# Attention heads taken in pairs, probabilities scaled on GpSimd, and unread 16-bit matmuls in TensorE's gaps, in a four-layer graph transformer kernel

## The chip, the cores and the metric

One core of one Trainium2 chip. The metric is the device time of one launch in microseconds (us). The kernel has no inner repetition: one launch computes the whole network once. TensorE (PE in the profile), VectorE (DVE), ScalarE (ACT), GpSimd (POOL) and SyncE (SP, which issues the transfers) each run a program of their own and meet at semaphores.

## The reference, cut to what matters

256 nodes with 768 features pass through four layers. Each layer adds to x the sum of a graph part and a mixing part of the normalised x, then a feed-forward or attention part of the newly normalised x.

```python
for each layer:
    xn = layernorm(x)
    x = x + gnn(xn, edges) + mix(xn)
    x = x + ffn(layernorm(x))

# three of the ffn parts hold a softmax attention over 12 heads of 64
attn = softmax((q * 64 ** -0.5) @ k.T, axis=-1)      # per head 256 x 256
o = attn @ v                                          # layer 2: times a gate per node and head
# the mix part of layer 3, again 12 heads
A = (q * 64 ** -0.5) @ k.T
numerator = 1.0 + A + 0.5 * A * A
attn = numerator / numerator.sum(axis=-1, keepdims=True)
out = attn @ v
# the graph part of layer 3, 12 heads: softmax over each node's incoming edges
e = leaky_relu(a1[src] + a2[dst]); alpha = exp(e - max) / sum; agg = alpha @ ft
```

Layers are counted 0 to 3. The softmax attentions are those of layers 1, 2 and 3, called att1, att2 and att3 below; layer 2's q and k go through a normalisation per head first. 

## The kernel before, in words

**Tiling.** The 256 nodes are two row tiles of 128 partitions (NT = 2, N = 256), the 768 features six chunks of 128 (KC = 6), and 12 heads of 64 (H = 12, DH = 64). An activation lies either by tokens (`tok`, nodes on partitions) or by features (`fea`, features on partitions, so that two heads share a chunk: the even one on partitions 0 to 63, the odd one on 64 to 127). `ToFeatures` (L561, transposes at L576) turns the first into the second. PSUM is eight banks of 128 x 512 float32. A float32 matmul runs as two passes, and the trace counts each as a matmul of its own.

**Stages and lanes.** The network is written as stages, each with one generator per engine (`t` TensorE, `v` VectorE, `a` ScalarE, `p` GpSimd, `s` SyncE). A lane is a list of stages with a share of the banks. Some lanes run side by side: in each layer the graph part and the mix part (the segments graph and mix, graph1 and mix1, ...) share the engines, and then a lane called main runs alone with all banks. Where two lanes meet, `side_by_side` (L251) writes each engine's program by always taking the next step of the lane whose clock is behind, and a lane's clock moves on by the numbers that the generators yield; a stage's `time` is the sum of its yields. So `time` decides the order in which two lanes' instructions stand on an engine, and nothing else. Every engine takes its instructions in that order. Waits on semaphores (`wait_ge`) do the rest: `fill` waits until a bank's previous user has been drained, `Stage.after` holds what a stage's first matmul waits for.

**Softmax attention** (`SoftmaxAttention`, L1616, in the lanes main1, main2, main3, alone on the engines). Twelve heads in a software pipeline of H + 3 iterations. In iteration i, TensorE multiplies the scores of head i (L1647: two matmuls with 64 rows, one per row tile, into one bank), turns the probabilities of head i - 2 (L1657, four transposes), and multiplies head i - 3 with the values (L1666: two matmuls that make 128 output rows, of which 64 are this head's). VectorE takes the row maximum out of the bank (L1676), multiplies it by minus the scale (L1678), inverts the row sums (L1683; in att2 times the gates, L1685), scales the probabilities (L1688, two instructions), and copies the turned ones out of the bank (L1695). ScalarE does the exponential with the scale and the row maximum (L1706, two per head, each followed by a read of its row sum) and copies the head's 64 rows out (L1714).

**Polynomial attention** (`PolynomialAttention`, lane mix3) runs beside `EdgeSoftmax` (lane graph3), which is the graph part's softmax for 12 heads. Per head: scores with 64 rows (L2138), a square on ScalarE (L2161), plus one on VectorE (L2169), the product with the values (L2147) and with ones for the sums (L2150), then the inverse and the product on VectorE (L2176 and L2177, both on 64 partitions). EdgeSoftmax takes one head per iteration: TensorE L1974 and L1983, ScalarE L2030 and L2036, and nine lines of VectorE from L1996 to L2018.

**LayerNorm** (L677) ends with VectorE's L707, waits in its middle for GpSimd's power (L647), and has no TensorE work. `next_norm` (layers 1 to 3) and `join` (where graph and mix part have been added) are a LayerNorm and a ToFeatures. `LinearFeatures` and `LinearTokens` with `parts` split float32 weights and activations into two halves each and multiply three times (L338 to L340); the weights' low half comes from GpSimd (`SplitPanel`, L293), the activation's from VectorE (`SplitActivation`, L331). L498 and L423 are linear layers without the split. In the Softmax attentions' surroundings: q, k and v linears before, one output projection (L498) behind.

What the change and the prediction's steps touch in main2 is the order of the linears there:

```python
for dst_, name, at in ((3, "l2_qb", 0), (4, "l2_kb", 2), (5, "l2_vb", 4)):
    lin = LinearTokens(S, k, [(PANELS["l2_qkv"] + at, later_parts)], 2, ...)
    if dst_ < 5:
        normed2.append(HeadNorm(S, k, tok(dst_), tok(6), small_g, after=[lin.done]))
```

HeadNorm is VectorE work (L2269, L2271, L2276 and others) with one power on GpSimd.

## Time and profile before

| | us |
|---|---|
| median of 3 runs | 1761.48 (1756.56 to 1763.17) |
| the profiled execution | 1761.01 |
| its span in the trace | 1759.2 |
| TensorE busy | 1515.9 (86%) |
| TensorE weight loads busy | 1129.2 (64%) |
| VectorE busy | 987.0 (56%) |
| ScalarE busy | 501.6 (29%) |
| GpSimd busy | 521.8 (30%) |
| mean granted TensorE clock | 0.908 |

The span is the time between the first and the last instruction in the trace; 1.8 us lie around it. The granted clock is what the chip lets TensorE run at: 1.0 is full speed (2.4 GHz), 0.5 half of it (1.2 GHz), and a figure between is a stretch with some of each. DMA engines move 181.7 MB, almost all weight panels.

### The profile page before, as it was taken

Reading aid. Unit: us, or ns where it says so; the run is one execution under the profiler, and the core shown is the slowest. Engines: PE = TensorE matmul, PEld = TensorE weight load, DVE = VectorE, ACT = ScalarE, POOL = GpSimd, SP = SyncE. Lnnn points to the kernel's source line nnn. Section 1 sums busy time; section 2 is a strip of 40 time slices with the busy share of each in tenths; the row PEclk is TensorE's granted clock in tenths of the full one; section 3 lists DMA queues with packets and bytes.
Section 4 is the critical chain, followed back from the end, with each engine's and each line's share of the span. In section 5 each row is a group of like instructions: output and inputs, shape, how many; then the busy total and the mean of one; then the engine's idle time right before and its main releaser. Section 6 shows DMA issues by size and latency. Waiting matters only on the chain. (4 is left out here: it accounts for less than half of the span.)

```text
span 1759.2 us, 16715 instructions
## 1 busy us (share of the span) xinstructions
PE 1515.9 (86%) x6491; PEld 1129.2 (64%) x6495; DVE 987.0 (56%) x1570; ACT 501.6 (29%) x899; POOL 521.8 (30%) x158
## 2 busy tenths in 40 slices
PE   6999987879988899799897779889967887788798
PEld 3576544556757666699767577556657566456675
DVE  5623879971037898544436436533366746785325
ACT  0005774530038765245100123001121301221112
POOL 0002866850027797358100050000026000001320
PEclk9999996889999999899897789989968889779899
DMA  4424312414334353631430340134051014102300
GB/s 168 161 99 143 99 38 70 144 55 143 153 109 125 92 170 130 263 135 54 180 120 24 113 143 23 54 145 169 17 235 36 1 39 179 63 1 94 124 0 19
DMA packets 30462, 181.71 MB, mean 103 GB/s; under 512 B 4640, under 2 KB 5152, under 8 KB 13736
## 3 DMA queue, kind: packets, MB, share of 16 engines
q1 hardware_dynamic: 30384, 180.64, 28.5%
q8 instruction: 52, 0.85, 0.2%
q14 instruction: 26, 0.21, 0.0%
HBM read 167.25 MB, written 0.79 MB: 96 GB/s over the span
## 5 line engine op out<-in xcount | busy, mean ns | idle before, releaser
L498 PE MATMUL bank<-panel,arena 128*128 128x384 f32 x1392 | 472.8, 492 | 7.4 <-ACT arena L2496 2.6
L1078 POOL TENSOR_TENSOR arena<-arena 128x1536 f32<-128x1536 f32 (+1 forms) x96 | 322.9, 3388 | 274.1 <-ACT arena L1048 273.7
L498 PEld LDWEIGHTS bank<-panel,arena 128*128 128x128 f32 x1392 | 265.0, 192 | 180.1 <-issue 6.2
L423 PE MATMUL bank<-arena,panel 128*128 128x256 f32 x1116 | 262.0, 384 | 20.9 <-ACT arena L2496 14.2
L423 PEld LDWEIGHTS bank<-arena,panel 128*128 128x128 f32 x1116 | 212.9, 193 | 58.8 <-issue 14.1
L1048 ACT ACTIVATE arena<-bank 128x512 f32<-128x512 f32 x384 | 202.2, 604 | 125.8 <-PE bank L1011 79.8
L1096 DVE TENSOR_REDUCE arena<-arena 128x32 f32<-128x2048 f32 x96 | 219.4, 2286 | 4.3 <-POOL arena L1078 1.1
L647 POOL TENSOR_TENSOR small_g<-small_g,exponents 128x2 f32<-128x2 f32 (+1 forms) x12 | 15.3, 1276 | 643.1 <-DVE small_g L703 631.9
L1011 PE MATMUL bank<-gate_pairs,gate_stack 128*128 128x512 f32 x384 | 164.3, 520 | 33.9 <-ACT arena L1048 30.0
L1011 PEld LDWEIGHTS bank<-gate_pairs,gate_stack 128*128 128x128 f32 x384 | 77.6, 206 | 81.6 <-ACT arena L1048 39.2
L2460 DVE COPY arena<-bank 128x384 f32<-128x384 f32 x52 | 28.7, 557 | 168.1 <-PE bank L498 168.0
L293 POOL TENSOR_TENSOR later_weight_low<-panel,later_weight_high 128x2304 fp32r<-128x2304 f32 x18 | 93.9, 5226 | 76.9 <-ACT later_weight_high L289 70.7
L1114 DVE TENSOR_TENSOR arena<-arena,bank 128x512 f32<-128x512 f32 (+1 forms) x96 | 71.9, 749 | 67.1 <-ACT arena L1048 66.3
L2496 ACT ACTIVATE arena<-bank,cols 128x256 f32<-128x256 f32 x51 | 22.4, 473 | 290.8 <-PE bank L2634 203.7
L576 PE MATMUL bank<-ident,arena 128*128 128x128 f32 x156 | 34.7, 389 | 67.7 <-DVE arena L707 65.2
L293 POOL TENSOR_TENSOR weight_low<-panel,weight_high 128x2304 fp32r<-128x2304 f32 x16 | 83.8, 5243 | 28.4 <-ACT weight_high L289 27.0
L289 ACT ACTIVATE later_weight_high<-panel 128x2304 fp32r<-128x2304 f32 x18 | 37.9, 2124 | 152.2 <-PE bank L340 52.0
L576 PEld LDWEIGHTS bank<-ident,arena 128*128 128x128 f32 x156 | 27.8, 203 | 75.5 <-DVE arena L707 69.9
L2030 ACT ACTIVATE arena<-bank,small_g 128x256 f32<-128x256 f32 x28 | 11.8, 471 | 200.5 <-PE bank L1974 154.7
L1706 ACT ACTIVATE arena<-bank,small_m 128x256 f32<-128x256 f32 x72 | 33.4, 470 | 108.5 <-DVE small_m L1678 108.5
L2489 DVE TENSOR_TENSOR arena<-bank,arena 128x384 f32<-128x384 f32 x40 | 22.0, 555 | 75.1 <-PE bank L498 54.9
L338 PE MATMUL bank<-later_weight_high,later_input_high 128*128 128x384 f32 x120 | 43.0, 359 | 15.7 <-issue 11.6
(353 smaller groups left out, 2419.9 us busy)
## 6 DMA issues: line engine op xcount, KB each, us to landing
panel<-in_panels SPq DMA_DIRECT2D x128, 1152.0 KB, 6.1
row_pair<-in_rows SPq DMA_DIRECT2D x15, 384.0 KB, 8.6
row<-in_rows SPq DMA_DIRECT2D x12, 384.0 KB, 5.6
gate_stack<-node_high SPq DMA_DIRECT2D x16, 192.0 KB, 2.8
gate_stack<-node_low SPq DMA_DIRECT2D x16, 192.0 KB, 3.2
gate_stack<-query_high SPq DMA_DIRECT2D x32, 96.0 KB, 2.2
gate_stack<-query_low SPq DMA_DIRECT2D x32, 96.0 KB, 2.2
arena<-in_x SPq DMA_DIRECT2D x2, 768.0 KB, 5.5
```

What stands on the lines that cost most here:

```text
L289: act.activation(self.high, self.load.ap, ACT.Copy).then_inc(*self.high_ready.by)
L293: pool.tensor_tensor(self.low, self.load.ap, self.high, ALU.subtract).then_inc(*self.ready.by)
L338: pe.matmul(ps, still[0], moving[0], start=start, stop=False)
L423: mm = pe.matmul(ps, w[:, c, o * P:(o + 1) * P], x[:, c, :], start=start, stop=stop)
L498: mm = pe.matmul(ps, x[:, c, t * P:(t + 1) * P], w[:, c, :], start=start, stop=stop)
L576: mm = pe.transpose(tile.ps[:, t * P:(t + 1) * P], self.x[:, t, c * P:(c + 1) * P], self.k.ident)
L1011: pe.matmul(tile.ps, self.stacks[b % 2][:, h, c * P:(c + 1) * P], self.pairs[:, n * 512:(n + 1) * 512], start=True, stop=True).then_inc(*t ...
L1048: act.activation(z[:, n * NB // 2:(n + 1) * NB // 2, h * LH:(h + 1) * LH], tile.ps.rearrange("p (n l) -> p n l", l=LH), ACT.Sigmoid).then_ ...
L1078: pool.tensor_tensor(z, z, q, ALU.mult).then_inc(*self.multiplied[i].by)
L1096: dve.tensor_reduce(self.out[:, c, b * NB:(b + 1) * NB], z, AX.X, ALU.add).then_inc(*self.summed[i].by)
L1114: self.lane.step("V", dve, dve.tensor_tensor(z, z, q, ALU.mult))
L1706: ins = act.activation(self.probs[i % 3][:, t, :], self.score[i].ps[:, t * N:(t + 1) * N], ACT.Exp, bias=self.nmax[:, i, t:t + 1], scale=s ...
```

## The change

1. `SoftmaxAttention` takes two heads at a time on TensorE. The scores of heads h and h + 1 (rows 0 to 63 and 64 to 127 of the array) are issued alternately into two banks; the products with the values are 64 columns wide each, go to the partitions 0 to 63 and 64 to 127 of one bank, and are issued alternately too; ScalarE copies both heads at once. Per head TensorE's value product has 64 output rows instead of 128.
2. The scale goes into q beforehand: `plus_col_scaled` (att1, att3) in the drain of the q linear, and for att2 one VectorE instruction on the two columns of the norm's weights. The row maximum is negated where it is taken (`negate=True`), so the separate multiplication is gone. The scaling of the probabilities moves from VectorE (two instructions) to GpSimd (one of 128 x 512 with the row sums' inverse as a broadcast operand).
3. There are four buffers for probabilities and four for turned ones (three and two before); the pipeline is H + 6 iterations long.
4. `PolynomialAttention` likewise takes pairs: scores in row halves, products and sums in column halves of one bank, one inverse and one product per pair on 128 partitions, four numerator buffers, and `time` 35.0 instead of 41.6.
5. `KeepWarm` is new: n bfloat16 matmuls of 128 x 512 from constants into a bank that nobody reads. It stands in eleven places: n = 18 behind the LayerNorm of each `next_norm` (three times) and of the first `join`, 26 behind that of the two later joins and of the norm n2 in main1, 36 behind the norms at the head of main1, 30 ahead of q1 (main1), 30 ahead of the second linear of main2 (`l2_kb`), and 24 ahead of `c3T` in main3.

The core of the diff (of rewritten bodies only the new lines stand here, the old ones stand in the code above):

```diff
     def t(self, pe):
+        for i in range(H + 6):
+            if i < H and i % 2 == 0:
+                c, pair = i // 2, (self.score[i], self.score[i + 1])
+                for tile in pair:
+                    fill(pe, tile)
+                for t in range(NT):
+                    for tile, r in zip(pair, (0, DH)):
+                        mm = pe.matmul(tile.ps[:, t * N:(t + 1) * N], self.qT[r:r + DH, c, t * P:(t + 1) * P],
+                                       self.kT[r:r + DH, c, :], start=True, stop=True)
+                        if t == NT - 1:
+                            mm.then_inc(*tile.filled.by)
+            if i % 2 == 0 and 0 <= i - 6 < H:
+                h = i - 6
+                tile = self.out[h]
                 fill(pe, tile)
+                pe.wait_ge(*self.turn[h + 1].drained.at)
+                for m in range(NT):
+                    for j, r in ((h, 0), (h + 1, DH)):
+                        mm = pe.matmul(tile.ps[r:r + DH, 0:N], self.value[:, m, j * DH:(j + 1) * DH],
+                                       self.turned[j % 4][:, m, :], start=(m == 0), stop=(m == NT - 1))
                 mm.then_inc(*tile.filled.by)
+            if 0 <= i - 3 < H:
+                h = i - 3
                 tile = self.turn[h]
                 fill(pe, tile)
                 pe.wait_ge(*self.normed[h].at)
                 for m in range(NT):
                     for t in range(NT):
                         mm = pe.transpose(tile.ps[:, m * N + t * P:m * N + (t + 1) * P],
+                                          self.probs[h % 4][:, t, m * P:(m + 1) * P], self.k.ident)
                 mm.then_inc(*tile.filled.by)
+            yield self.time / (H + 6)
...
     def v(self, dve):
+        for i in range(H + 6):
+            if 0 <= i - 4 < H:
+                h = i - 4
+                if h >= 4:
+                    dve.wait_ge(*self.out[(h - 4) // 2 * 2].filled.at)
+                dve.wait_ge(*self.turn[h].filled.at)
+                dve.tensor_copy(self.turned[h % 4], self.turn[h].ps.rearrange("p (m n) -> p m n", m=NT)).then_inc(
+                    *self.turn[h].drained.by)
             if i < H:
                 dve.wait_ge(*self.score[i].filled.at)
+                dve.tensor_reduce(self.nmax[:, i, :], self.score[i].ps.rearrange("p (t n) -> p t n", t=NT),
+                                  AX.X, ALU.max, negate=True).then_inc(*self.maxed[i].by)
             if 0 <= i - 1 < H:
                 h = i - 1
                 dve.wait_ge(*self.score[h].drained.at)
+                ins = dve.reciprocal(self.rsum[:, h, :], self.rsum[:, h, :])
                 if self.gates is not None:
+                    step(ins)
+                    ins = dve.tensor_tensor(self.rsum[:, h, :], self.rsum[:, h, :], self.gates[:, :, h], ALU.mult)
+                ins.then_inc(*self.inverted[h].by)
+    def p(self, pool):
+        for i in range(H + 6):
+            if 0 <= i - 1 < H:
+                h = i - 1
+                probs = self.probs[h % 4]
+                pool.wait_ge(*self.inverted[h].at)
+                pool.tensor_tensor(probs, probs, self.rsum[:, h, :].unsqueeze(2).to_broadcast([P, NT, N]),
+                                   ALU.mult).then_inc(*self.normed[h].by)
+            yield self.time / (H + 6)
...
     def a(self, act):
+        for i in range(H + 6):
             if i < H:
+                if i >= 4:
+                    act.wait_ge(*self.turn[i - 4].filled.at)
                 act.wait_ge(*self.maxed[i].at)
                 for t in range(NT):
+                    ins = act.activation(self.probs[i % 4][:, t, :], self.score[i].ps[:, t * N:(t + 1) * N], ACT.Exp,
+                                         bias=self.nmax[:, i, t:t + 1], accum_out=self.rsum[:, i, t:t + 1])
                 ins.then_inc(*self.score[i].drained.by)
+            if i % 2 == 1 and 0 <= i - 7 < H:
+                h = i - 7
                 act.wait_ge(*self.out[h].filled.at)
+                act.activation(self.outT[:, h // 2, :], self.out[h].ps[:, 0:N],
...
     def t(self, pe):
         wait_all(pe, self.after)
+        for h in range(0, H + 2, 2):
+            if h < H:
+                c, pair = h // 2, (self.score[h], self.score[h + 1])
+                for tile in pair:
+                    fill(pe, tile)
                 for m in range(NT):
+                    for tile, r in zip(pair, (0, DH)):
+                        mm = pe.matmul(tile.ps[:, m * N:(m + 1) * N], self.kT[r:r + DH, c, m * P:(m + 1) * P],
+                                       self.qT[r:r + DH, c, :], start=True, stop=True)
+                        if m == NT - 1:
+                            mm.then_inc(*tile.filled.by)
+                yield 2.0
+            if h >= 2:
+                out = self.out[h - 2]
+                fill(pe, out)
+                pe.wait_ge(*self.raised[h - 1].at)
+                heads = ((h - 2, 0), (h - 1, DH))
                 for m in range(NT):
+                    for j, r in heads:
+                        pe.matmul(out.ps[r:r + DH, 0:N], self.value[:, m, j * DH:(j + 1) * DH],
+                                  self.num[j % 4][:, m, :], start=(m == 0), stop=(m == NT - 1))
                 for m in range(NT):
+                    for j, r in heads:
+                        mm = pe.matmul(out.ps[r:r + DH, N:2 * N], self.k.ones[:, 0:DH], self.num[j % 4][:, m, :],
...
     def v(self, dve):
+        for h in range(0, H + 2, 2):
+            yield 2.0
+            if h < H:
+                for j in (h, h + 1):
+                    num = self.num[j % 4]
+                    dve.wait_ge(*self.score[j].drained.at)
+                    dve.tensor_scalar(num, num, 1.0, None, ALU.add).then_inc(*self.raised[j].by)
+            yield 1.5
+            if h >= 2:
+                out = self.out[h - 2]
+                dve.wait_ge(*out.filled.at)
+                if h >= 4:
+                    dve.wait_ge(*self.out[h - 4].drained.at)
+                self.lane.step("V", dve, dve.reciprocal(self.inv, out.ps[:, N:2 * N]))
+                dve.tensor_tensor(self.outT[:, (h - 2) // 2, :], out.ps[:, 0:N], self.inv,
+                                  ALU.mult).then_inc(*out.drained.by)
+            yield 1.5
...
+class KeepWarm(Stage):
+
+    time = 0.0
+
+    def __init__(self, lane, k, n):
+        super().__init__(lane)
+        self.k, self.n = k, n
+        self.tile = lane.tile()
+        self.tile.drained = self.tile.before.drained
+
+    def t(self, pe):
+        fill(pe, self.tile)
+        still, moving = self.k.ident.bitcast(BF16)[:, 0:P], self.k.iota.bitcast(BF16)
+        for i in range(self.n):
+            mm = pe.matmul(self.tile.ps, still, moving, start=True, stop=True)
+        mm.then_inc(*self.tile.filled.by)
+        yield 0.0
...
+def plus_col_scaled(k, dst, name, factor):
+    return lambda eng, i, ps: eng.tensor_scalar(dst[:, i, :], ps, k.col(name, i), factor, ALU.add, ALU.mult)
...
             n = LayerNorm(S, k, X, XN, eps, small_g, after=after)
             joined_norms.append(n.done)
+            KeepWarm(S, k, 18 if other is None else 26)
             return ToFeatures(S, k, XN, copy(XNT), after=[n.done])
...
+            KeepWarm(S, k, 36)
...
+            KeepWarm(S, k, 30)
+            q1 = LinearFeatures(S, k, [(PANELS["l1_wq"], later_parts)], KC, plus_col_scaled(k, fea(6), "l1_bq", DH ** -0.5), "V",
...
+            scaled_norm = Vector(S, lambda dve, step: dve.tensor_scalar(q_norm, q_norm, DH ** -0.5, None, ALU.mult),
+                                 time=0.5)
+
             normed2 = []
...
                     qkv2 = qkv2 + PanelParts(S, k, [PANELS["l2_qkv"] + i for i in (4, 5)], later_buffers,
                                              low_after=[normed2[0].done]).parts
+                if dst_ == 4:
+                    KeepWarm(S, k, 30)
                 lin = LinearTokens(S, k, [(PANELS["l2_qkv"] + at, later_parts)], 2, plus_row(tok(dst_), r_),
                                    after=[sx2.done], drain_after=[r_], rows=[r_], parts=qkv2[at:at + 2])
                 r_.freed = lin.done
...
             cb3 = Vector(S, combine3, time=4.0, after=[lg3.done])
             comb3T = u(13)[0:EX, 0:N]
+            KeepWarm(S, k, 24)
             c3T = TurnNarrow(S, k, comb3, EX, comb3T, after=[cb3.done])
```

How the change moves instructions on the engines, as they stand in each program (names as in the code; `x8` is a count of equal instructions in a row, and each float32 matmul is one instruction here and two in the trace).

TensorE in att1 before, from the scores' first row on: six score matmuls are three heads, four L1657 are one head's transposes, and two L1666 one head's value product.

```order
L1647 MATMUL bank<-arena 128x256 x6
L1657 MATMUL bank<-ident,arena 128x128 x4
L1647 MATMUL bank<-arena 128x256 x2
L1657 MATMUL bank<-ident,arena 128x128 x4
L1666 MATMUL bank<-arena 128x256 x2
L1647 MATMUL bank<-arena 128x256 x2
L1657 MATMUL bank<-ident,arena 128x128 x4
L1666 MATMUL bank<-arena 128x256 x2
```

The same place now (L1668 are the transposes, L1658 the value product).

```order
L1647 MATMUL bank<-arena 128x256 x8
L1668 MATMUL bank<-ident,arena 128x128 x4
L1647 MATMUL bank<-arena 128x256 x4
L1668 MATMUL bank<-ident,arena 128x128 x8
L1647 MATMUL bank<-arena 128x256 x4
L1658 MATMUL bank<-arena 64x256 x4
L1668 MATMUL bank<-ident,arena 128x128 x8
L1647 MATMUL bank<-arena 128x256 x4
L1658 MATMUL bank<-arena 64x256 x4
```

A round of one head (scores, transposes, product) has become a round of two, and the first value product now stands behind the scores of eight heads, where it stood behind those of four.

TensorE where PolynomialAttention and EdgeSoftmax meet, before: L1974 and L1983 are EdgeSoftmax, the others the polynomial attention.

```order
L2138 MATMUL bank<-arena 128x256 x2
L1974 MATMUL bank<-arena,ones 128x128 x2
L1983 MATMUL bank<-ident,arena 128x128 x4
L2138 MATMUL bank<-arena 128x256 x2
L2147 MATMUL bank<-arena 128x256 x2
L2150 MATMUL bank<-arena,ones 128x256 x2
L1974 MATMUL bank<-arena,ones 128x128 x2
L1983 MATMUL bank<-ident,arena 128x128 x4
```

Now (L1980 and L1989 are EdgeSoftmax; L2146, L2158 and L2162 the polynomial attention's scores, products and sums):

```order
L2146 MATMUL bank<-arena 128x256 x4
L1980 MATMUL bank<-arena,ones 128x128 x2
L1989 MATMUL bank<-ident,arena 128x128 x4
L2146 MATMUL bank<-arena 128x256 x4
L1980 MATMUL bank<-arena,ones 128x128 x2
L1989 MATMUL bank<-ident,arena 128x128 x4
L2158 MATMUL bank<-arena 64x256 x4
L2162 MATMUL bank<-arena,ones 64x256 x4
L1980 MATMUL bank<-arena,ones 128x128 x2
```

Each iteration of EdgeSoftmax stood between the scores of one head and those of the next; now scores and products of a pair alternate with it.

VectorE at the same place, before: one iteration of EdgeSoftmax beside one head.

```order
L2018 TENSOR_SCALAR arena<-arena,small_g 128x256 x2
L2169 TENSOR_SCALAR arena<-arena 128x512
L2176 RECIPROCAL arena<-bank 64x256
L2177 TENSOR_TENSOR arena<-bank,arena 64x256
L1996 TENSOR_SCALAR arena<-ident,small_g 128x128 x2
L2003 SCALAR_TENSOR_TENSOR arena<-arena 128x512
```

Now, from the same point (L2024 and L2002 are EdgeSoftmax's last and first line, L2186, L2193 and L2194 the polynomial attention's):

```order
L2024 TENSOR_SCALAR arena<-arena,small_g 128x256 x2
L2186 TENSOR_SCALAR arena<-arena 128x512 x2
L2193 RECIPROCAL arena<-bank 128x256
L2194 TENSOR_TENSOR arena<-bank,arena 128x256
L2002 TENSOR_SCALAR arena<-ident,small_g 128x128 x2
L2009 SCALAR_TENSOR_TENSOR arena<-arena 128x512
```

Each head's inverse on 64 partitions has become one for a pair on 128, in every second round.

## Rows read from the trace of the kernel before

**Rows 1.** Windows; columns: length, PE, PEld, DVE, ACT, POOL busy (count), granted clock, DMA, GB/s.

```profile
1066.64:1102.49 35.85, 33.32 (x156) 23.90 (x157) 26.11 (x73) 17.50 (x61) 0.00 (x0) 0.95 0.04 12
1372.45:1411.70 39.25, 36.77 (x145) 25.08 (x145) 29.32 (x85) 16.22 (x60) 0.00 (x0) 0.78 0.00 0
1517.23:1598.77 81.54, 68.45 (x285) 51.89 (x285) 58.64 (x103) 19.77 (x39) 0.00 (x0) 0.75 0.10 35
1705.10:1739.04 33.94, 30.95 (x145) 21.38 (x145) 27.38 (x73) 16.22 (x60) 0.00 (x0) 0.95 0.00 1
```

**Rows 2.** Timeline of PE in att1: start, us, line, operands, count, [idle before, releaser].

```profile
1066.64 1.96 PE L1647 MATMUL bank<-arena 64*128 64x256 f32 x12 [0.85 <-DVE arena L2485]
...
1080.40 1.13 PE L1647 MATMUL bank<-arena 64*128 64x256 f32 x4
1081.46 0.66 PE L1657 MATMUL bank<-ident,arena 128*128 128x128 f32 x4
1081.95 1.03 PE L1666 MATMUL bank<-arena 128*128 128x256 f32 x4
```

**Rows 3.** Timeline of DVE in att1, the same round.

```profile
1081.56 0.69 DVE L1676 TENSOR_REDUCE small_m<-bank 128x2 f32<-128x512 f32 x1 [0.30 <-PE bank L1647]
...
1082.56 0.62 DVE L1688 TENSOR_SCALAR arena<-arena,small_m 128x256 f32<-128x256 f32 x2
1083.09 0.68 DVE L1695 COPY arena<-bank 128x512 f32<-128x512 f32 x1
```

**Rows 4.** Groups by line and form: count, busy us, mean ns, idle before and releaser.

```profile
L1078 POOL TENSOR_TENSOR arena<-arena 128x1408 f32<-128x1408 f32 x48 | 154.1, 3237 | 164.5 <-ACT arena L1048 164.5
...
L2176 DVE RECIPROCAL arena<-bank 64x256 f32<-64x256 f32 x12 | 21.1, 1755 | 9.1 <-PE bank L2150 9.0
```

**Rows 5.** Timeline of DVE and POOL in main2, HeadNorm beside the split of a panel.

```profile
1341.53 1.76 DVE L2276 TENSOR_TENSOR arena<-arena,small_g 128x1536 f32<-128x1536 f32 x1 [4.27 <-POOL small_g L647]
1343.37 10.13 POOL L293 TENSOR_TENSOR later_weight_low<-panel,later_weight_high 128x2304 fp32r<-128x2304 f32 x2 [1.87 <-DVE arena L2276]
1348.48 6.63 DVE L2271 TENSOR_TENSOR arena<-arena,small_g 128x1536 f32<-128x1536 f32 x1
```

**Rows 6.** Timeline of DVE and PE: EdgeSoftmax alone, then beside the polynomial attention.

```profile
1504.31 0.47 DVE L1996 TENSOR_SCALAR arena<-ident,small_g 128x128 f32<-128x128 f32 x2
1510.60 0.48 DVE L1996 TENSOR_SCALAR arena<-ident,small_g 128x128 f32<-128x128 f32 x2
...
1530.59 1.19 PE L1974 MATMUL bank<-arena,ones 128*128 128x128 f32 x4 [2.77 <-DVE arena L1996]
1541.27 1.19 PE L1974 MATMUL bank<-arena,ones 128*128 128x128 f32 x4 [2.92 <-DVE arena L1996]
```

**Rows 7.** Windows behind four gaps of TensorE, columns as in Rows 1.

```profile
863.30:867.20 3.90, 3.89 (x9) 3.17 (x10) 0.42 (x1) 0.00 (x0) 0.00 (x0) 0.50 0.00 0
1169.90:1174.40 4.50, 4.50 (x7) 2.43 (x8) 0.74 (x2) 0.00 (x0) 0.00 (x0) 0.50 0.71 285
1436.00:1440.60 4.60, 4.52 (x11) 3.65 (x12) 1.32 (x4) 0.00 (x0) 0.00 (x0) 0.50 0.00 0
1021.60:1027.60 6.00, 6.00 (x28) 6.00 (x29) 0.48 (x1) 0.00 (x0) 0.00 (x0) 0.50 0.56 197
```

**Rows 8.** Timeline of PE, then PE's waits (total us, times, longest).

```profile
49.12 2.76 PE L840 MATMUL bank<-arena 128*128 128x512 bf16 x16
1140.97 2.82 PE L576 MATMUL bank<-ident,arena 128*128 128x128 f32 x12 [7.35 <-DVE arena L707]
1144.63 2.86 PE L423 MATMUL bank<-arena,panel 128*128 128x256 f32 x12 [0.84 <-DVE arena L2472]
1325.48 0.41 PE L338 MATMUL bank<-later_weight_high,later_input_high 128*128 128x384 f32 x1 [1.31 <-issue]
...
PE bank L576 <- DVE arena L707: 65.2, 10, 9.9
...
PE bank L338 <- issue: 11.6, 2, 10.3
```

180 lines of the change are left out of this document (53 added, 127 removed).

## The prediction

> **What bounds the kernel now.** I read the busy shares first (TensorE 86%, nothing else over 56%), then windows by stage, since the change touches a few stages only. In att1 and att3 [rows 1] TensorE is busy 33.3 of 35.9 us and 31.0 of 33.9 with a granted clock of 0.95; VectorE has 26.1 and 27.4. The timeline [rows 2] shows it tight: scores start at 1080.40, transposes at 1081.46, the value product at 1081.95; that is 1.06, 0.49 and, for the product of the same length as the scores less what overlaps, 0.96: 2.51 us per head, without a gap. VectorE [rows 3] waits 0.30 us for the next scores and works 2.2. So TensorE ends each round, VectorE closely behind. att2 is the same at clock 0.78, hence 39.3 us. The polynomial attention is another kind: 81.5 us, TensorE 68.5 busy at 0.75, VectorE 58.6 [rows 1]; one EdgeSoftmax iteration follows the last 10.7 us later (1530.59 to 1541.27), and TensorE stands idle 2.8 to 2.9 us for it [rows 6]: TensorE and VectorE wait for each other in turn, which also leaves TensorE at half clock for much of it. The chain of waits says the rest: TensorE waits 65 us in ten places for LayerNorm (L707) [rows 8], and some work behind such gaps runs at 0.50 [rows 7].
>
> **Softmax attentions.** Rows that do not overlap show what halves can do: the opening x12 are three heads, which one after the other take 3 x 1.06 = 3.2 us, and they took 1.96 [rows 2]: heads 0 and 1, on different rows of the array, ran at the same time. So a pair's scores cost one head's, 1.07. Of column halves at the same time the trace has nothing; bounds: 1.07 (as for rows) and 1.92 per pair (no overlap, as [rows 2] for two heads). I take 1.07, since the nearest rows are the row halves', where two streams into two banks ran together; here two streams write two halves of one bank's partitions. Transposes stay at about 0.5 per head. A pair: 1.07 + 1.07 + 1.05 = 3.2, or 1.6 per head against 2.51.
>
> The others must keep up with 1.6. VectorE loses the probability scaling and L1678: copy and maximum, 0.6 each with what overlaps taken off [rows 3], and a small inverse of 0.1 leave 1.3. ScalarE had 17.5 us for twelve heads, 1.46 each [rows 1], with one copy per head; one per pair makes about 1.3. GpSimd is new here. Its 1408-wide product of two SBUF operands takes 3.24 us [rows 4], so 512 wide 1.18; at worst it costs a fixed part besides (the trace has no small one with a broadcast operand), which is a rival below. With 1.2 it is under 1.6.
>
> The pipeline got longer. Opening, from the first scores to the first transposes: 1.1 scores, 0.6 maximum, 1.35 exponentials, 0.2 inverse, 1.4 GpSimd, 0.5 of handovers = 5.2. Later rounds start at 7.6, 10.9 and 14.1; from there the last round and a tail of transposes, copy, product and ScalarE's copy with nothing beside them take 10.6. Sum 24.7 against 33.3 (window att1 less 2.6 us of RouteScores' matmuls at its end). TensorE idles 2.6 us in the opening, and behind such gaps it ran at half clock before; I add 2.3. So 27: **-7 each** for att1 and att3. att2 starts at low clock and has a gate product in its VectorE chain (0.2 per head): 39.3 to 29.5, **-9.7**. The scale moved into q costs nothing: same instructions with a second operand, and one small one on VectorE in a stretch in which it waits. Together -24. Ends: -30 (clock kept) and -14 (column halves with no overlap, below).
>
> **Polynomial attention.** What decides afterwards is VectorE's own list, which the order shows. An EdgeSoftmax iteration alone is 6.3 us from L1996 to L1996 [rows 6], of which 0.4 is a wait that the pair's work now fills. From the first scores: five iterations (7.2 with the opening wait, 3 x 6.35, 6.0) = 32.3; raises 0.8 per pair (two of 512 columns; L1688 [rows 3] works two of 256 off in 0.53), five of them = 4.0; an inverse and a product per pair. The inverse takes 1.76 for 256 columns on 64 partitions [rows 4], taken as the same on 128, since the 128-partition instructions of [rows 3] cost by columns; with the product 2.2, five times, the last but one with a wait of 0.2, = 11.2. Sum 47.5. Then the last pair's raise (0.8), the last two pairs' products and sums (2.1 each at full rate by the halves above) and an inverse with its product (2.2), 7.0 with handovers taken as hidden, and of the graph part's aggregation, which used to lie under the last heads, an estimated 4. 58.5 against 81.5: -23. I take **-21**, because I let nothing wait for TensorE in it. Ends -27 and -13 (product halves with no overlap -4, four more micro-waits of 1).
>
> **Unread matmuls.** Sixteen bfloat16 ones, of 512 and 256 columns in equal number, took 2.76 us [rows 8]; by columns one of 512 is 0.22. So 18 are 4.0 us, 26 are 5.7, 30 are 6.6, 36 are 7.9. The gaps for LayerNorm are 6.5 us on average, up to 9.9 [rows 8], and the filler stands between the last real work and the ToFeatures: it is hidden and costs nothing. What they can give is the work behind them that ran at 0.50: 3.9, 4.5, 4.6 and 6.0 us [rows 7], which at full clock halves: 1.95 + 2.25 + 2.3 + 3.0 = 9.5. **-9**. The joins, n2 and c3T get nothing in my sum: behind their transposes TensorE stands again (L338 waits 11.6 us in two places [rows 8]) or the gap outlasts the filler, so the clock can fall once more. The 30 ahead of `l2_kb` stand in a gap of 1.31 us and so delay that linear by 6.6 - 1.3 = 5.3 us; the next one waits 10.3 us anyway, for its panel's low half from GpSimd [rows 8], so the delay is covered. If that cover is gone it costs up to 5.3. Ends -11 and +5.
>
> The transposes speak for it too: at 1140.97 they follow a gap of 7.35 us, and L423 behind them takes 2.86 for twelve, full rate [rows 8]: the clock rose while only transposes ran. The Trainium skill, "TensorE: Matmul & The Clock Gate", "Part 4: PE-mode transpose", says that transposes do not count as TensorE being busy. By it the transposes behind each filler of `next_norm` would lose the clock again, those three would give nothing (-6.5 less), and the time be 1713.5. The row says otherwise, and I keep it.
>
> **Sum.** 1761.0 (profiled execution, 0.5 under the median of the runs shown) - 24 - 21 - 9 = **1707**.
>
> **Rivals.**
> - **Column halves do not run at the same time.** For it: no row of the trace has them. Against: row halves do. Product 1.92 per pair instead of 1.07: 18 pairs x 0.85 = 15, and 4 in the polynomial stage: 1726. Chance 0.15.
> - **The unread matmuls do not do what they are for** (clock not held, or the gain is taken up by the next wait, or the 30 ahead of `l2_kb` come to light): -9 is gone, 1716. For it: most of the 65 us of waits end on VectorE, whatever TensorE's clock. By windows the half-clock work is small beside the gaps, and both bounds lie in the range. Chance 0.12.
> - **VectorE and GpSimd take turns.** L2271, two SBUF inputs, takes 6.63 us while GpSimd splits a panel; L2276, same size, takes 1.76 before it [rows 5]. In the attention VectorE's copy and maximum have one PSUM input, which speaks against it; only att2's gate product has two SBUF inputs. If they took turns, 1.3 + 1.2 = 2.6 per head with handovers: 36 heads x 1.0 more = +36, 1743. Chance 0.05. The Trainium skill, "GPSIMD Engine Reference", "8. Key points", says that GpSimd shares its SBUF interfaces with VectorE and contends with instructions of two SBUF inputs, which L2271 agrees with.
> - **Slower: GpSimd's product with a broadcast operand costs 4 us.** In the softmax attentions it would be the bound, one per head: 12 x 4 + 7 = 55 us each, 165 against 106.4 for the three before: +59, less 30 elsewhere: 1790. It gets level with before at 36 T + 21 = 106.4 + 30, T = 3.2 us per head, and is slower by over 0.5% from 3.45. Against: 1.18 by width; three times that is far. One instruction more per head on GpSimd's queue has nothing else behind it in these stretches (POOL busy 0.00 in all four windows of [rows 1]). Chance 0.05.
>
> **How the numbers follow.** Forecast 0.60, column halves 0.15, fillers 0.12, taking turns 0.05, GpSimd 4 us 0.05, and 0.03 for gains that cancel in places I have not seen (no change). The range takes the forecast's own ends (1690 to 1722) and both middle rivals, and the two together: 1688 to 1735; it leaves out the last three. 0.5% is about what a measurement of this kernel can tell from no change; all but the last two cases are faster by more: faster 0.92, same 0.03, slower 0.05.
>
> **What would show it.** In att1's timeline: score records of two heads overlapping, eight product records in about 1.1 us (1.9 in the rival), rounds of 3.2 us, L1703 on GpSimd at 1.2 us and VectorE's copy still 0.68. L1703 above 1.6 us makes GpSimd the bound. In the polynomial window: 60 us, L2193 at 1.76, TensorE waiting for VectorE throughout. At fillers: granted clock near 1 in the four windows; ToFeatures starting no later after L707 than before. Wrong, if the three attentions together save less than 14 us, if the polynomial stage saves less than 13, or if the total moves by 9 us or less.

## The result, and the profile after

The changed kernel took 1706.08 us (median of 4 runs, 1696.98 to 1714.99) against 1762.33 us for the kernel before (4 runs): a ratio of 0.968 with a 95% interval of 0.965 to 0.971. In a second job it took 1708.68 us (5 runs, 1704.57 to 1713.10), ratio 0.971 (0.969 to 0.973). The forecast was 1707, with 1688 to 1735 as its range.

The profiled execution was the longest of the four, 1714.99 us. The page's head, with the busy times of the whole span:

```profile
span 1712.8 us, 17121 instructions
PE 1507.0 (88%) x6750; PEld 1098.7 (64%) x6765; DVE 948.2 (55%) x1451; ACT 494.1 (29%) x881; POOL 559.1 (33%) x194
```

Part of its length has nothing to do with the change. The ToFeatures of the first join, behind everything of layer 0 that the change leaves alone, starts at 738.8 us here, at 732.3 in the kernel before and at 728.6 in the second job's profile of the same changed kernel. So segments between fixed places are compared below, not absolute times.

The windows of att1, att2, the polynomial attention up to its projection, and att3, then the stretch from that projection to the next ToFeatures (columns as in [rows 1]):

```profile
1069.87:1094.57 24.70, 20.58 (x145) 13.65 (x145) 17.02 (x37) 13.36 (x53) 12.41 (x12) 0.93 0.05 17
1365.25:1391.73 26.48, 22.33 (x144) 14.77 (x144) 20.43 (x49) 14.01 (x54) 12.50 (x12) 0.87 0.00 1
1495.14:1550.64 55.50, 36.01 (x212) 23.71 (x212) 43.19 (x88) 19.07 (x39) 0.00 (x0) 0.75 0.14 50
1667.35:1692.64 25.29, 20.70 (x144) 13.72 (x144) 18.12 (x37) 13.73 (x54) 12.41 (x12) 0.93 0.01 1
1550.64:1584.39 33.75, 32.14 (x145) 21.39 (x146) 11.95 (x19) 4.14 (x2) 0.70 (x1) 0.91 0.16 50
```

Beside [rows 1]: att1 24.7 us, where the kernel before took 33.3 up to RouteScores' matmuls; att2 26.5 against 39.2, att3 25.3 against 33.9. Together 30.0 us less. TensorE, 91 to 94% busy in these stages before, is busy 82 to 84% now, and GpSimd, at zero before, works 12.4 to 12.5 us in each. The polynomial window fell by 26.0, from 81.5 to 55.5, at the same mean clock of 0.75. The stretch behind it grew: 22.9 us before (1598.77 to 1621.63), 33.8 now. Window and stretch together fell by 15.1 us, from 104.4 to 89.3.

A middle round of att1 on TensorE, to be read against [rows 2]:

```profile
1081.54 1.13 PE L1647 MATMUL bank<-arena 64*128 64x256 f32 x8
1082.60 1.08 PE L1658 MATMUL bank<-arena 128*64 128x256 f32 x8
1083.62 1.09 PE L1668 MATMUL bank<-ident,arena 128*128 128x128 f32 x8
```

Eight score records take what four took, 1.13 us, and eight product records 1.08, where four of full width took 1.03. The next scores start at 1084.64: 3.10 us for two heads. The same round on VectorE and GpSimd, one head of it:

```profile
1082.48 0.67 DVE L1681 COPY arena<-bank 128x512 f32<-128x512 f32 x1
1083.07 0.68 DVE L1685 TENSOR_REDUCE small_m<-bank 128x2 f32<-128x512 f32 x1
1083.67 0.16 DVE L1690 RECIPROCAL small_m<-small_m 128x2 f32<-128x2 f32 x1
...
1083.91 1.04 POOL L1703 TENSOR_TENSOR arena<-arena,small_m 128x512 f32<-128x512 f32 x1 [0.22 <-DVE small_m L1690]
```

GpSimd's product takes 1.04 us, and VectorE's copy and maximum keep the 0.68 and 0.69 of [rows 3] beside it: the two engines don't slow each other here.

The end of the polynomial attention on TensorE before the change. L2067 is the graph part's aggregation, and the projection (L498) follows it:

```profile
1583.45 2.79 PE L2067 MATMUL bank<-arena 128*128 128x64 f32 x24
...
1589.06 5.47 PE L2067 MATMUL bank<-arena 128*128 128x64 f32 x48
...
1596.14 2.79 PE L2067 MATMUL bank<-arena 128*128 128x64 f32 x24
```

The last pair now, VectorE first and TensorE below it:

```profile
1547.91 0.56 DVE L2529 TENSOR_TENSOR arena<-bank,arena 128x384 f32<-128x384 f32 x1 [2.83 <-PE bank L2073]
1548.38 1.75 DVE L2193 RECIPROCAL arena<-bank 128x256 f32<-128x256 f32 x1
```

```profile
1544.98 2.89 PE L2073 MATMUL bank<-arena 128*128 128x64 f32 x24
1550.64 4.21 PE L498 MATMUL bank<-panel,arena 128*128 128x384 f32 x6 [2.77 <-DVE arena L2194]
1554.65 3.62 PE L2073 MATMUL bank<-arena 128*128 128x64 f32 x24
1558.11 2.15 PE L498 MATMUL bank<-panel,arena 128*128 128x384 f32 x6
1560.10 2.79 PE L2073 MATMUL bank<-arena 128*128 128x64 f32 x24
1562.72 2.15 PE L498 MATMUL bank<-panel,arena 128*128 128x384 f32 x6
1564.71 2.79 PE L2073 MATMUL bank<-arena 128*128 128x64 f32 x24
```

L2073 is the aggregation now. One group of 24 records runs ahead of the projection (L498) and three, 3.62 + 2.79 + 2.79 = 9.2 us, run between its matmuls. Before the change all four groups lay ahead of the projection, 11.05 us of a stretch (1574.60 to 1598.77) in which TensorE was busy without a gap; so they were not hidden in waits there, they were part of the window. VectorE's last inverse (1548.38) stands behind a drain of the aggregation (L2529), which waited 2.83 us.

A filler, and the ToFeatures behind it, in the kernel as changed:

```profile
1128.44 5.56 PE L2437 MATMUL bank<-iota,ident 128*128 128x512 bf16 x25
1135.73 1.53 PE L576 MATMUL bank<-ident,arena 128*128 128x128 f32 x12 [1.73 <-DVE arena L707]
```

The filler ends before LayerNorm does and delays nothing. The twelve transposes take 1.53 us where [rows 8] had 2.82; this holds for seven of the eight ToFeatures behind a filler, and the eighth takes 1.64. In the kernel before, the granted clock over just these transposes and over the matmuls behind them reads:

```profile
1140.97:1143.79 2.82, 2.82 (x12) 2.42 (x12) 2.02 (x5) 0.00 (x0) 0.00 (x0) 0.50 0.00 0
1144.63:1147.49 2.86, 2.86 (x13) 2.55 (x14) 2.83 (x2) 0.00 (x0) 0.00 (x0) 1.00 0.00 0
```

So the transposes themselves had been at half clock.

### The profile page after: what moved, and what is told of

Same layout as the page of the kernel before. It is cut to its first block and busy times, and to the rows that moved or that the text cites. A ratio compares the mean times of both kernels' runs of the same rounds, so it can differ in the third digit from the quotient of the medians.

```text
span 1712.8 us, 17121 instructions
## 1 busy us (share of the span) xinstructions
PE 1507.0 (88%) x6750; PEld 1098.7 (64%) x6765; DVE 948.2 (55%) x1451; ACT 494.1 (29%) x881; POOL 559.1 (33%) x194
## 5 line engine op out<-in xcount | busy, mean ns | idle before, releaser
L498 PE MATMUL bank<-panel,arena 128*128 128x384 f32 x1392 | 474.5, 493 | 10.8 <-DVE arena L2194 2.8
L498 PEld LDWEIGHTS bank<-panel,arena 128*128 128x128 f32 x1392 | 265.2, 192 | 183.1 <-issue 6.6
L423 PE MATMUL bank<-arena,panel 128*128 128x256 f32 x1116 | 267.0, 390 | 21.3 <-ACT arena L2536 13.8
L423 PEld LDWEIGHTS bank<-arena,panel 128*128 128x128 f32 x1116 | 215.8, 195 | 60.2 <-issue 13.2
L2529 DVE TENSOR_TENSOR arena<-bank,arena 128x384 f32<-128x384 f32 x40 | 22.0, 555 | 91.3 <-PE bank L498 54.9
L2437 PE MATMUL bank<-iota,ident 128*128 128x512 bf16 x259 | 61.0, 393 | 0.8 <-issue 0.2
L1703 POOL TENSOR_TENSOR arena<-arena,small_m 128x512 f32<-128x512 f32 x36 | 37.3, 1041 | 57.4 <-DVE small_m L1690 37.9
L338 PE MATMUL bank<-later_weight_high,later_input_high 128*128 128x384 f32 x120 | 43.1, 359 | 12.5 <-DVE later_input_low L331 6.2
```

Of the source, the lines that this page charges most:

```text
L338: pe.matmul(ps, still[0], moving[0], start=start, stop=False)
L423: mm = pe.matmul(ps, w[:, c, o * P:(o + 1) * P], x[:, c, :], start=start, stop=stop)
L498: mm = pe.matmul(ps, x[:, c, t * P:(t + 1) * P], w[:, c, :], start=start, stop=stop)
L1703: pool.tensor_tensor(probs, probs, self.rsum[:, h, :].unsqueeze(2).to_broadcast([P, NT, N]), ALU.mult).then_inc(*self.normed[h].by)
L2437: mm = pe.matmul(self.tile.ps, still, moving, start=True, stop=True)
```

## The experiments

All ratios are to the kernel before on the same chip, with their 95% intervals. The yardstick and the three runs that take a part back were on one chip; products of full width, the scaling on VectorE, the first fillers of transposes and all yields times 1.5 on a second; the other four on a third. The kernel before had medians of 1761.25, 1758.13 and 1760.25 us there, so where one of the last eight is compared with the yardstick by medians, up to 3 us can be the chip. The segments between the ToFeatures of two kernels' profiles are finer than the medians, whose intervals are some 4 us on either side.

### The yardstick

The changed kernel again, unedited.

> The changed kernel again, as the yardstick for the three beside it. Theory: its profiled execution was 6 us slower in a stretch that the change does not touch (before the first join), so the time here is 1700 to 1710, 0.966 to 0.971 of before. Rival: the 1697 and 1700 of the four runs were the lucky ones and it sits at 1714.

Measured: 1708.68 us, 0.971 (0.969 to 0.973). Its profile has the same stages to 0.2 us as the first one (att1 24.69, att2 26.47, att3 25.29, polynomial attention to the next ToFeatures 89.4), with a first segment 10 us shorter. The theory holds; over both jobs the times spread from 1697 to 1715.

### Each part taken back

No fillers:

```diff
-            KeepWarm(S, k, 18 if other is None else 26)
...
-                if dst_ == 4:
-                    KeepWarm(S, k, 30)
```

(and the other places alike)

> All eleven unread fillers taken out, the rest as changed. Theory, from the trace of the changed kernel (each transposes-group behind a LayerNorm 1.53 us where it was 2.82, ten places, and the half-clock windows behind): the fillers are worth 8 to 12 us, so 1714 to 1718, and the transposes are back at 2.82. Rival (LayerNorm's chain decides, TensorE's clock is worth nothing there): within 3 us of the changed kernel.

Measured: 1718.22 us, 0.976 (0.974 to 0.979), so the fillers are worth 9.5 us by the medians. By the segments of the two profiles, with and without: 127.6 and 127.8 (layer 0's experts), 149.3 and 149.9 (layer 1's graph and mix), 119.9 and 122.6 (the head of main1 up to n2), 26.9 and 27.6 (behind n2), 127.5 and 130.4 (layer 2's graph and mix), 122.5 and 122.7 (main2), 171.7 and 174.9 (layer 3's graph and mix), 128.4 and 128.6 (main3): 10.7 in all, nearly all of it behind `next_norm` and in the head of main1. (Layer 2's 127.5 us came again in nine other profiles to 0.2 us, and 130.2 in one, so its 2.9 rest on more than one pair.) The attentions take the same in both to 0.01 us. Without fillers the transposes are back at 2.82, in eight places and not the ten expected.

SoftmaxAttention as before:

```diff
-            att1 = SoftmaxAttention(S, k, fea(6), fea(7), tok(8), fea(9), probs_places, turned_places, small_m,
+            att1 = SoftmaxAttention(S, k, fea(6), fea(7), tok(8), fea(9), DH ** -0.5,
+                                    places(15, 3), places(16, 2), small_m,
```

(and att2 and att3; the class and the drains of q are the old ones)

> SoftmaxAttention as before (one head at a time, scaling on VectorE), the other parts as changed. Theory: the three attentions are worth 30 us (8.6, 12.8 and 8.6 by the traces), so 1735 to 1739. Rival: part of att2's 12.8 is the fillers' doing (it starts at a better clock), then the attentions alone are worth 24 to 26 and att2 here takes 35 to 37 us instead of 39.25.

Measured: 1740.33 us, 0.989 (0.987 to 0.991): 31.6 us by the medians, a little more than expected. Windows: 33.29, 39.21 and 33.92, as before the change to 0.04 us. So the fillers did nothing for att2; its whole 12.7 us is the new form's. The rival is out.

PolynomialAttention as before:

```diff
-                                       [view(19, 0), view(19, 512), view(19, 1024), view(20, 0)], u(20)[:, 512:768],
-                                       DH ** -0.5,
+                                       [view(19, 0), view(19, 512)], u(19)[:, 1024:1280], DH ** -0.5,
```

(with the old class)

> PolynomialAttention as before, the other parts as changed. Theory: the pair form is worth 15 us over the whole stretch (26 in the window up to the projection, 11 given back since the aggregation's matmuls no longer lie under it), so about 1721. Rival (my prediction's term): 21, so 1727.

Measured: 1726.20 us, 0.979 (0.977 to 0.982): 17.5 us by the medians, between the two. The profiles decide it: from the first scores to the next ToFeatures 105.6 us with the old form and 89.4 with the new one, 16.2 us; the kernel before took 104.4, so its first profile makes it 15.1. The three parts add up to 9.5 + 31.6 + 17.5 = 58.6 by medians and 10.7 + 30 + 16.2 = 57 by segments, against 52.6 by the yardstick's median. Whether the difference of 4 to 6 us is the spread of the medians or the parts are worth less together than one by one is not shown.

### Inside the softmax attention

Products of full width, one head after the other:

```diff
-                    for j, r in ((h, 0), (h + 1, DH)):
-                        mm = pe.matmul(tile.ps[r:r + DH, 0:N], self.value[:, m, j * DH:(j + 1) * DH],
+                        mm = pe.matmul(tile.ps[:, (j - h) * N:(j - h + 1) * N], self.value[:, m, (h // 2) * P:(h // 2 + 1) * P],
```

> In SoftmaxAttention the products of a pair go 128 columns wide into two halves of the bank's width, as before the change (one after the other), and ScalarE copies twice; all else as changed. Theory: column halves run at the same time and that is 0.85 us a pair, with TensorE the bound in the middle rounds: att1 24.7 to 29 us, in all 10 to 15 us more, about 1721. Rival: TensorE has slack by now (20.6 of 24.7 us busy), the chain of VectorE and GpSimd sets the rounds, and it costs under 4 us.

(ScalarE also copies twice a pair here, once per half of the bank.) Measured: 1721.05 us, 0.978 (0.975 to 0.981), 12.4 us over the yardstick. Windows 29.22, 31.37 and 30.24, so +4.5, +4.9 and +5.0. TensorE in att1:

```profile
1071.92 1.14 PE L1647 MATMUL bank<-arena 64*128 64x256 f32 x8
1072.98 1.99 PE L1658 MATMUL bank<-arena 128*128 128x256 f32 x8
1074.82 1.04 PE L1668 MATMUL bank<-ident,arena 128*128 128x128 f32 x8
```

The product takes 1.99 us, 0.91 more than in halves. Column halves run at the same time, and TensorE is the bound of the middle rounds: 18 pairs at 0.91 are 16.4 us, and the windows grew by 14.4. The medians show 2 us less; in this profile the segment of layer 1's graph and mix, which the edit does not touch, is 2.5 us shorter than in the yardstick's.

The order of the four matmuls:

```diff
-                for m in range(NT):
-                    for j, r in ((h, 0), (h + 1, DH)):
+                for j, r in ((h, 0), (h + 1, DH)):
+                    for m in range(NT):
```

> The four matmuls of a pair's value product in the order head h twice, then head h + 1 twice, instead of alternately; all else as changed. Theory: column halves run at the same time only where neighbours in TensorE's queue are on different halves; so of four matmuls only the middle two overlap, eight records take about 1.5 us instead of 1.08 (two streams one after the other: 1.97), and att1 goes from 24.7 to about 27: +6 in all. Rival: the queue looks further ahead or order does not matter: 1.08.

Measured: 1709.83 us, 0.972 (0.970 to 0.974), att1 24.73 us. TensorE:

```profile
1072.28 1.09 PE L1658 MATMUL bank<-arena 128*64 128x256 f32 x8
1073.30 1.09 PE L1668 MATMUL bank<-ident,arena 128*128 128x128 f32 x8
```

My theory is wrong: two matmuls for one half and then two for the other overlap as well as alternating ones. What lets them overlap is which half they use, not their order, at least among four in a row.

The scaling back on VectorE:

```diff
+                for t in range(NT):
+                    p = self.probs[h % 4][:, t, :]
+                    ins = dve.tensor_scalar(p, p, self.rsum[:, h, t:t + 1], None, ALU.mult)
+                ins.then_inc(*self.normed[h].by)
```

(GpSimd's part is taken out.)

> The scaling of the probabilities back on VectorE (two instructions), all else as changed. Theory: VectorE then needs 1.3 + 0.53 = 1.85 us a head, 3.7 a pair against rounds of 3.1: 0.6 x 6 x 3 = 11 us more, less about 3 since the opening has no hop to GpSimd: 1715 to 1720. Rival: GpSimd is the slower place (1.04 us against 0.53 and a handover) and the time falls or stays.

Measured: 1713.29 us, 0.974 (0.972 to 0.976), 4.6 us over the yardstick and below the 1715 to 1720 expected. Windows 27.43, 31.36 and 27.97: +2.7, +4.9 (att2 has the gate product as well) and +2.7, 10.3 in all. VectorE runs without a gap:

```profile
1071.72 0.68 DVE L1681 COPY arena<-bank 128x512 f32<-128x512 f32 x1
1072.32 0.68 DVE L1685 TENSOR_REDUCE small_m<-bank 128x2 f32<-128x512 f32 x1
1072.92 0.15 DVE L1690 RECIPROCAL small_m<-small_m 128x2 f32<-128x2 f32 x1
1073.11 0.61 DVE L1697 TENSOR_SCALAR arena<-arena,small_m 128x256 f32<-128x256 f32 x2
```

From one copy to the next it is 1.92 us a head, 3.84 a pair against 3.10. So taking the pair form without the move to GpSimd would have made VectorE the bound. The attentions' windows say 10 us, the medians 5; in this profile too the segment of layer 1's graph and mix is 2.5 us shorter than in the yardstick's, so part of the difference is such drift.

### The fillers

Transposes for matmuls:

```diff
-        still, moving = self.k.ident.bitcast(BF16)[:, 0:P], self.k.iota.bitcast(BF16)
-        for i in range(self.n):
-            mm = pe.matmul(self.tile.ps, still, moving, start=True, stop=True)
+        for i in range(self.n * 5 // 3):
+            mm = pe.transpose(self.tile.ps[:, 0:P], self.k.ident, self.k.ident)
```

> The unread matmuls replaced by float32 transposes of 128 x 128, five for every three, so that they last as long. Theory: transposes keep TensorE's clock up as well as matmuls do: the transposes behind LayerNorm stay at 1.53 us for twelve, 1705 to 1712. Rival (transposes do not count as work for the clock): they are back at 2.82 and the time is that without fillers, 1718.

Measured: 1712.87 us, 0.975 (0.973 to 0.977), and neither theory's picture: of the eight ToFeatures three were at 1.53, the others from 1.96 to 2.56. The fillers had come out shorter than meant, 3.44 us for `next_norm` where the matmuls take 4.06 in the yardstick's profile. The first `next_norm`:

```profile
854.14 3.44 PE L2436 MATMUL bank<-ident 128*128 128x128 f32 x30
859.65 2.41 PE L576 MATMUL bank<-ident,arena 128*128 128x128 f32 x12 [2.08 <-DVE arena L707]
```

So it was done again with 15 transposes for every 8 matmuls:

```diff
-        for i in range(self.n * 5 // 3):
+        for i in range(self.n * 15 // 8):
```

> Fillers of transposes as before, but 15 for every 8 matmuls, so that they last as long as the matmuls did (the 5 for 3 lasted 3.44 us where 18 matmuls took 3.83). Theory: what the first trial lost against matmuls was length; the twelve transposes behind LayerNorm are at 1.53 us in all places, and the ratio is within 0.002 of the changed kernel's. Rival: transposes hold the clock only in part whatever their length; some groups stay at 2 us or more and the ratio is 0.974 to 0.976.

Measured: 1709.00 us, 0.971 (0.969 to 0.973), the yardstick's ratio. The same place:

```profile
855.65 3.77 PE L2436 MATMUL bank<-ident 128*128 128x128 f32 x33
861.16 1.53 PE L576 MATMUL bank<-ident,arena 128*128 128x128 f32 x12 [1.75 <-DVE arena L707]
```

Seven of eight are at 1.53, one at 1.85. The filler is still 0.29 us shorter than that of matmuls: the 18 to be matched had been read as 3.83 us from a profile that shows only 17 of them. Transposes keep the clock up about as well as matmuls. What decides at a place is not shown, and it is not the idle time behind the filler alone: with the short fillers 2.42 and 2.46 us of it left the transposes at 1.53 and 2.08 left them at 2.41, and 1.95 us left them at 2.12 in one place and at 1.53 in another.

Five of eleven fillers:

```diff
-            KeepWarm(S, k, 18 if other is None else 26)
...
-            KeepWarm(S, k, 24)
```

(also n2's 26 and the 30 ahead of `l2_kb`; the three of `next_norm` and the two at the head of main1 stay)

> Only five fillers are kept: the three of next_norm (18 each) and the two at the head of main1 (36 and 30); those of the three joins, of n2, ahead of l2_kb and ahead of c3T are out. Theory: the six are worth 1.3 us together by the segments of the traces (0.2, 0.7, 0.2 and 0.2), so the ratio stays within 0.002 of the changed kernel's 0.971. Rival: they hold the clock for later stretches and the ratio rises to 0.974.

Measured: 1704.30 us, 0.968 (0.966 to 0.970). The intervals overlap, so it is the same or slightly faster: no gain of the other six fillers shows. Its transposes behind a join are at 2.82 again and the segments there are no longer for it (127.7 and 122.3 us against 127.6 and 122.5); behind n2 it is 0.5 us longer.

### The end of the polynomial attention

All yields times 1.5:

```diff
-        self.time = 5.0 * (H // 2 + 1)
+        self.time = 7.5 * (H // 2 + 1)
...
-                yield 2.0
+                yield 3.0
```

(and the other yields alike)

> PolynomialAttention with all its yields and its time times 1.5 (52.5 instead of 35.0): the graph part's 48 aggregation matmuls (L2073) then stand between the last pairs' scores and products instead of in front of and inside the projection. Theory: what the pair form gave back after the window, 11 us of which 9.2 are these matmuls, comes back in part: the stage from the first scores to the next ToFeatures 89.4 to 80 to 84 us, 1699 to 1703. Rival: VectorE's list sets the stage and a later last pair costs as much: 89 us or more, no change.

Measured: 1711.87 us, 0.974 (0.971 to 0.976), stage 92.9 us. The rival's number was right. TensorE at its end:

```profile
1540.56 8.25 PE L2073 MATMUL bank<-arena 128*128 128x64 f32 x72
1548.74 1.13 PE L2146 MATMUL bank<-arena 64*128 64x256 f32 x8
...
1554.41 1.03 PE L2158 MATMUL bank<-arena 128*64 128x256 f32 x8
1555.27 1.03 PE L2162 MATMUL bank<-arena,ones 128*64 128x256 f32 x8
1561.26 1.01 PE L498 MATMUL bank<-panel,arena 128*128 128x384 f32 x1 [4.95 <-DVE arena L2194]
```

The aggregation now pushes the last pair's scores back, and the projection waits 4.95 us for its inverse with nothing left to put there. The lines show TensorE's order at work beside VectorE's list, which the rival did not name.

VectorE's yields times 0.95, the others times 1.1:

```diff
-        self.time = 5.0 * (H // 2 + 1)
+        self.time = 5.5 * (H // 2 + 1)
...
-            yield 2.0
+            yield 1.9
```

> PolynomialAttention's yields: TensorE's and ScalarE's times 1.1, VectorE's times 0.95. On TensorE the aggregation (L2073, three of four groups) then stands behind the last pair's products and ahead of the projection, and on VectorE the last inverse (L2193) stands ahead of the aggregation's drains (L2529) instead of behind the first. Theory: in the changed kernel VectorE's last inverse stood 2.83 us behind a drain that waited for TensorE, and TensorE then idled 2.77 us ahead of the projection; both go, and the stage from the first scores to the next ToFeatures is 85 to 87 us instead of 89.4. Rival (as the pace of 1.5 showed, VectorE's list sets the stage): 89 us or more.

Measured: 1701.89 us, 0.969 (0.966 to 0.972), stage 88.0 us. VectorE and TensorE:

```profile
1539.33 1.76 DVE L2193 RECIPROCAL arena<-bank 128x256 f32<-128x256 f32 x1
1541.12 0.42 DVE L2194 TENSOR_TENSOR arena<-bank,arena 128x256 f32<-128x256 f32 x1
1541.85 0.56 DVE L2529 TENSOR_TENSOR arena<-bank,arena 128x384 f32<-128x384 f32 x1 [0.31 <-PE bank L2073]
```

```profile
1538.92 8.25 PE L2073 MATMUL bank<-arena 128*128 128x64 f32 x72
1547.01 2.15 PE L498 MATMUL bank<-panel,arena 128*128 128x384 f32 x6
```

Both waits are gone as meant, and the projection follows the aggregation without a gap. But the stage gained only 1.4 us of the 2.4 to 4.4 expected: the last products end at about 1539, 54.5 us after the stage's first scores at 1484.52, where the yardstick has them 50 us after. My reading, which no run separates, is that the slower pace for TensorE puts its pairs later behind EdgeSoftmax. The medians (1701.9 and 1708.7) can't tell the two kernels apart with certainty; their intervals overlap.

## Why the prediction came out, point by point

**The total.** 1707 against 1706.1 and 1708.7. That it came so close is luck: two of its three terms missed by 5 to 6 us each, the third by up to 2, and the misses cancelled. -24 - 21 - 9 = -54 was by the segments -30 - 16 - 11 = -57, and the medians show -56.3 and -52.6.

**Softmax attentions, -24, measured -30.** The mechanism is as forecast: rounds of 3.10 us (3.2 forecast), scores 1.13 and products 1.08 (1.07), VectorE under TensorE, GpSimd 1.04 a head (1.18). What failed is the price of the ends of the pipeline: 24.7 us for the chain without clock loss, and 2.3 for half clock. In both runs with transposes as fillers att1 happened to run at full clock throughout; in the second of them:

```profile
1066.09:1089.21 23.12, 19.01 (x145) 12.64 (x145) 16.81 (x37) 13.35 (x53) 12.41 (x12) 1.00 0.06 18
```

So the chain is 23.1 us and the clock costs 1.6, at 0.93 in the changed kernel's window, where the forecast had 27.0 for the two. In that run the last of the score rounds starts 13.2 us after the first scores (14.1 forecast), as the first transposes come 4.3 us after them (5.2 forecast), and the rest takes 9.9 (10.6 forecast). In the changed kernel's first profile all of the clock loss lies in one round behind the opening, 1074.77 to 1078.40, at a granted clock of 0.55. There is a slip in the prediction's sum as well: 33.3 less 27 is 6.3 for att1, not 7, so its own terms give -23 and not -24. For att2 it was 26.5 against 29.5, though it begins at a low clock (0.87 in the mean). Before the change att2 took 5.9 us more than att1, at clock 0.78 instead of 0.95; now it takes 1.8 more, TensorE being busy for 84% of it instead of 94%. The prediction's outer bound, -30, was the right value.

**Polynomial attention, -21, measured -15 (the two first profiles) and -16 (the form taken back).** VectorE's list held: the window is 55.5 us, and the list came to 54.5 up to the projection (the 60 us that was to show it has the aggregation and the margin in it). The step that failed is the last term. The aggregation, "an estimated 4" uncovered, was 9.2 us of matmuls that now stand among the projection's; the projection's first six matmuls ran slowly as well, 4.21 us against 2.15 for the next ones. The window gave 26.0, the stretch behind it took back 10.9. I had priced the pair form in the window it was visible in, and taken as hidden most of the aggregation that this window had held; it was moved, not hidden.

**Fillers, -9, measured -9.5 (medians) and -10.7 (segments).** The sum was about right, but not its parts. The half-clock windows behind `next_norm` were worth 1.95, 2.25 and 2.3 by the forecast; measured were 0.6, 2.9 and 3.2, the last two with the transposes, 1.3 us each, which the forecast left out. The head of main1 was worth 3.0 by the forecast and 2.7 measured. The prediction had said that the clock rose "while only transposes ran". The clock did rise to full by L423, but the transposes themselves ran at 0.50. That next to nothing would be gained at the joins, n2 and c3T held (0.2 to 0.7 us a place, and the kernel with five fillers is no slower). The 30 ahead of `l2_kb` were covered, as forecast: main2 takes 122.5 us with them and 122.7 without.

**The Trainium skill's rule on transposes.** By it the fillers of `next_norm` would have given nothing, and the time been 1713.5. The runs decide against it here. The Trainium skill, "TensorE: Matmul & The Clock Gate", "Part 4: PE-mode transpose", has transposes not count as TensorE being busy; fillers made of nothing but transposes gave the same ratio as matmuls (0.971) and left the clock full for the transposes behind them at seven of eight places. The shorter ones of the first trial did so at three of eight, at a ratio of 0.975.

**The rivals.** Column halves not at the same time: excluded by the 1.08 us; the experiment that made them full width puts its price in the softmax attentions at 12.4 us by medians and 14.4 by windows, forecast 15. VectorE and GpSimd in turns: excluded, copy and maximum keep their 0.68 us beside L1703. By the Trainium skill, "GPSIMD Engine Reference", "8. Key points", GpSimd contends with VectorE's instructions that have two SBUF inputs; copy and maximum read PSUM alone, and the trace agrees with the rule in this. GpSimd at 4 us: 1.04, far below the break-even of 3.2.

## What to carry to other kernels

When a stage beside another is shortened, ask what other work stood inside the window that you measure, where it will stand afterwards, and add it there before adding up the gain; here 11 of 26 us came back that way, and putting more of that work ahead of the last pair made it worse. Where two heads fill only half the rows or half the columns of TensorE's array each, put them side by side, and move what VectorE can spare to an idle GpSimd at the same time, since otherwise VectorE takes over as the bound. A filler for the clock can raise it and still gain nothing: behind the joins the transposes went from 2.82 to 1.53 us and the segments shrank by 0.2 us each. Five of eleven did all that the eleven did, and taking fillers out by place is what tells which.

## What the runs showed of the hardware that was not expected

- Matmuls on two column halves of the array overlap whether they alternate or come two and two: eight records in 1.08 and 1.09 us, against 1.99 at full width.
- Transposes keep the granted clock up about as matmuls do, once the filler is long enough. At the first `next_norm` 3.44 us of them with 2.08 us idle behind left twelve transposes at 2.41 us, 3.77 us with 1.75 idle left them at 1.53; without a filler they took 2.82.
- Unchanged stretches differ between executions by as much as a stage under study gains: the first join's ToFeatures came at 727.0 to 738.8 us, though they ran no different instructions before that point (but for a filler in some). And layer 2's graph and mix took 127.5 us with all fillers and 124.8 in the kernel with five, which lacks n2's filler before it and the join's at its end; 2.2 us of the difference are one group of sixteen matmuls behind the same waits, at a granted clock of 0.71 in the yardstick and of 1.00 in the kernel with five; what keeps the clock there is not shown. The group in the yardstick, then in the kernel with five:

```profile
1265.07 7.64 PE L2073 MATMUL bank<-arena 128*128 128x384 f32 x16 [0.69 <-ACT arena L2048]
1273.21 5.43 PE L2073 MATMUL bank<-arena 128*128 128x384 f32 x16 [0.69 <-ACT arena L2048]
```
